# Attention layer on eight cores: key rotations, logarithms, sines and late bias steps issued at other places

## The chip, the cores and the metric

The kernel runs on all 8 cores of one Trainium2 chip, one program on each, with no traffic between the cores. The time is in device microseconds (us) of the slowest core; lower is better. Cores 0 to 3 lie on one die, cores 4 to 7 on the other.

## The reference

What is computed, all in fp32, for one sequence of 2048 rows of 128 (16 heads of 64):

```python
x = L0_attn_x                                  # (1, 2048, 128)
qkv = (x @ qkv_w.T).reshape(1, S, 3, 16, 64)
q, k = rope(q, cos(pos * freqs), sin(pos * freqs)), rope(k, ...)
scores = einsum('bhqd,bhkd->bhqk', q, k) / 8
kb = -max(bias_p, .01) * log1p(max(bias_a, .01) * abs(pos_k - pos_q))
attn = softmax(scores + kb)
x = layernorm(x + (attn @ v) @ out_w.T)
x = layernorm(x + x @ sign(ffn_weight).T)
```

`rope` turns each half of a head's 64 columns against the other half with the cosines and sines of the positions.

## The kernel before

**Tiles and units.** Each core owns 256 of the 2048 query rows and computes the keys and values of all rows itself. The heads are worked in 8 pairs. A pair has two units, one for each 128 query rows, so there are 16 units, u = 0 to 15 (pair = u // 2). A unit has two steps of scores: step i = 2u covers one half of the 2048 keys, i = 2u + 1 the other, for both heads h of the pair.

**What happens to a unit.**
- `score(i)` on TensorE writes four banks of PSUM (`sc_ps`). It waits until the biases of step i - 1 have been added, since there is only one set of these banks.
- `bias_and_maximum(i, h)` on VectorE adds the logarithm of the distance, which lies in `toe`, and takes the maximum (L585, L593). For the first unit of a pair, `bias` waits until the logarithm of head n = 2 * pair + h has been written (`logged`, n + 3).
- `exponential(u, h)` on ScalarE (L779).
- `turn_squares(u, h)` on VectorE transposes blocks of 32 by 32 (L607), then SyncE's queue moves the blocks to their places with 16 DMAs (`move(u)`, L284).
- `times_v(u)` on TensorE (L428, into `o_ps`), ScalarE copies the result (L787), `project_out(u)` (L438) multiplies by the output weights, and `residual(u, h)` on VectorE adds it (L626).

**What feeds them.** TensorE projects keys, values and queries of later pairs inside the loop (`loop_job`, L372, L375, L379); ScalarE empties each of the three `g_ps` banks with a copy (`empty(job)`, L717, L740, L743). In an odd unit u up to 7 the jobs are V, K, V, K, Q; in an even one V, K, V, K; from unit 9 on only V, V. ScalarE also makes the table `log(1 + a * distance)` of a head (`logarithm(n)`, L766) in a ring of three buffers. In an odd unit u it makes heads u + 4 and u + 5.

**The rotation.** The keys and queries of a pair are rotated by GpSimd: first `rotate(queue, pair)` (L244 to L251) swaps partitions into the tile `rot` with four DMAs, after all of the pair's keys are copied and after the pair before has been rotated (`k_added`); then GpSimd multiplies, multiplies and adds (L354, L355, L358), twice over. The four DMAs stand in ScalarE's instruction stream, except those of pair 1 and pair 3, which stand in SyncE's: for pair 3 behind `move(2)`.

**The order around the change.** Every engine runs its instructions in the written order. One turn u of the loop is:
- TensorE: `times_v(u)`, `score(2u + 6)`, the projections, `project_out(u)`, `score(2u + 7)`.
- ScalarE: exponential (u + 2, 0), copy of o, exponential (u + 2, 1), in an odd unit `logarithm(u + 4)`, the copies of the projections, in an odd unit `logarithm(u + 5)`, in an even one the rotation's DMAs.
- VectorE: bias of step 2u + 5 (both heads), the two transposes of unit u + 2, bias of step 2u + 6 (both heads), reciprocal, residual of unit u.

**The opening.** Pair 0 is rotated by VectorE. VectorE reduces the angles (L530 to L541); ScalarE takes sines (L749, L753, L754); VectorE makes cosines of them (L551 to L557); TensorE spreads both over the partitions (jobs TC, TS, TQ; L385 to L390) and ScalarE copies them to `rope_t`; VectorE then rotates (L564 to L567). ScalarE's copies of Q and QR (L740) wait for a scale that VectorE makes behind the angles (L548).

Of the kernel before, what the change touches and what calls it, by code (L numbers as in the profile page):

```python
# [18 lines left out]
Q = S // CORES  # L19
# [4 lines left out]
W = S // 4  # L24
# [9 lines left out]
UNITS = NPAIR * QT  # L34
# [23 lines left out]

FIRST = [("Q", 0), ("QR", 0)] + [(kind, 0, c) for c in range(4) for kind in ("K", "KR")]
TABLES = [("TC", 0), ("TS", 0), ("TC", 1), ("TS", 1), ("TQ",), ("TC", 2), ("TS", 2), ("TC", 3), ("TS", 3)]
OPENING = FIRST[:8] + TABLES + FIRST[8:]

# [22 lines left out]
def layer(nc, a):  # L87
    with ExitStack() as ctx:
# [167 lines left out]
        def _(sp):  # L256
# [18 lines left out]
            def move(u):  # L275

                if u >= UNITS - 1:
                    return
                sp.wait_ge(squares, 2 * u + 2)
                if u >= 2:  # L280
                    sp.wait_ge(pv_done, u - 1)
                for r in range(4):
                    for i in range(4):
                        sp.dma_start(pM[32 * r:32 * r + 32, u % 2, :, i].rearrange("p h n q -> p h (n q)"),  # L284
                                     prob_all[32 * i:32 * i + 32, u % 2, :, MV * r:MV * r + MV]
                                     ).then_inc(moved[u % 2][r // 2], 16)
# [19 lines left out]
            move(1)  # L306
            for u in range(UNITS):
                move(u + 2)
                if u == 0:
                    rotate(sp, 3)  # L310


            sp.wait_ge(k_added, 2 * (NPAIR - 1))
# [47 lines left out]
        def _(pe):  # L361
# [99 lines left out]
                nc.tensor.matmul(sc_ps[:, t, 0:DM], x1T[:, t, :], sgn, start=True, stop=True).then_inc(ffn_done, 1)  # L461

            pe.wait_ge(w_first_in, 16)
            pe.wait_ge(xqT_in, 16)
            for job in OPENING:
                if job[0] == "K":
                    pe.wait_ge(xT_in[job[2]], 16)
                if job == TABLES[0]:

                    pe.wait_ge(proj_out, 4)  # L470
                    for _ in range(3):
                        nc.tensor.matmul(sc_ps[:, 3], w_first[:, 0], xT[:, 0:W], start=True, stop=True)
                    pe.wait_ge(sel_in, 64)
                    pe.wait_ge(sel_done, 2)
                    pe.wait_ge(cosines, 6)
                    pe.wait_ge(sines, 6)
                project(job)
# [41 lines left out]
        def _(dve):  # L519
# [82 lines left out]
            def turn_squares(u, h):  # L602
# [3 lines left out]
                dve.wait_ge(exp_done, 2 * u + h + 1)  # L606
                vec.transpose(prob[u % 2][h], prob[u % 2][h]).then_inc(squares, 1)  # L607

            def invert(u):
                if u >= UNITS:  # L610
                    return
                r = u % RING
                dve.wait_ge(exp_done, 2 * u + 2)
                if u >= RING:
                    dve.wait_ge(y_added, 2 * (u - RING + 1))
                vec.reciprocal(inv_sum[:, r, :], row_sum[:, r, :]).then_inc(inv_done, 1)
# [21 lines left out]
            for u in range(-1, UNITS):  # L638
                for h in range(2):
                    bias_and_maximum(2 * u + 5, h)  # L640
                for h in range(2):
                    turn_squares(u + 2, h)
                for h in range(2):
                    bias_and_maximum(2 * u + 6, h)
                invert(u + 2)
                if 0 <= u < UNITS - 3:
                    residual(u, 0)
                    residual(u, 1)
# [50 lines left out]
        def _(act):  # L699
            sca = nc.scalar  # L700
            act.dma_start(ang, a["positions"][:, :]).then_inc(angle_in, 16)
            act.dma_start(w_first, a["w_first"][:, :, :]).then_inc(w_first_in, 16)
            act.dma_start(xqT[:], a["xqT"][:, :]).then_inc(xqT_in, 16)
            for c in range(4):
                act.dma_start(xT[:, W * c:W * c + W], a["xT"][:, W * c:W * c + W]).then_inc(xT_in[c], 16)

            def empty(job):
                n = number[job]
# [34 lines left out]
                        sca.activation(keys_of(to, job[2]), bank, ACT.Copy).then_inc(proj_out, 1)  # L743

            sca.preload_act_table_set("trig_and_small")
            for job in OPENING[:4]:
                empty(job)
            act.wait_ge(angles, 1)
            sca.activation(half_s, ang, ACT.Sin, scale=0.5).then_inc(sines, 1)  # L749
# [2 lines left out]
                rows = slice(32 * c, 32 * c + 32)  # L752
                sca.activation(tq_rhs[rows, Q + WQ * c:Q + WQ * c + WQ], ang[rows, W:EXT], ACT.Sin).then_inc(sines, 1)  # L753
            sca.activation(sin_q, ang, ACT.Sin).then_inc(sines, 1)  # L754
            for job in OPENING[4:]:
                empty(job)
            sca.preload_act_table_set("natural_log_exp_and_others")

# [67 lines left out]
            logarithm(3)  # L826
            for job in FILL[3][4:]:
                empty(job)
            rotate(act, 2)
            for job in FILL[4]:  # L830
                empty(job)
            logarithm(4)
            for job in loop_job[0]:
                empty(job)
            for u in range(UNITS):
                exponential(u + 2, 0)
                copy_output(u)
                if u == UNITS - 1:
                    row_away(0)
                exponential(u + 2, 1)  # L840
                if u % 2:
                    logarithm(u + 4)
                if u:
                    for job in loop_job[u]:
                        empty(job)
                if u % 2:
                    logarithm(u + 5)
                elif u and (u + 6) // 2 < NPAIR:
                    rotate(act, (u + 6) // 2)
                if u == UNITS - 3:  # L850
                    turned_away(0)
                    turned_away(2)
                if u == UNITS - 2:
                    turned_away(4)
                    turned_away(6)
                    sca.preload_act_table_set("sqrt_and_others")
                    deviation(0, 1)
# [57 lines left out]
```

## Time and profile before

| what | us |
|---|---|
| median of 3 runs (289.52 to 291.32) | 289.87 |
| the profiled execution's own time | 290.45 |
| its span on core 5, the slowest | 288.7 |
| spans of the other cores | 282.0 to 286.6, at clocks of 0.823 to 0.853 |
| TensorE, matmul busy on core 5 | 254.5 (88%) |
| VectorE busy | 192.0 (67%) |
| ScalarE busy | 160.4 (56%) |
| GpSimd busy | 117.4 (41%) |
| TensorE's share of the chain that ended last | 57% |

The profiled execution is 1.8 us longer than its span (what lies around the first and last instruction) and 0.58 us above the median. The rows further down give for each instruction or run of equal instructions its start in us from the start of the span, its duration in us, the engine (a q behind the name is that engine's DMA issue), the line of the kernel, the operation and its tiles, how many, and in brackets how long the engine stood idle before it and what ended that. A row can stand for several equal instructions; its duration is their sum.

### The profile page before, as it was taken

The numbers are of one execution on the slowest core, as the hardware profiler recorded it, in microseconds if no ns is written. First come the engines' busy times: TensorE is split into PE (matmuls) and PEld (weight loads), VectorE is DVE, ScalarE is ACT, GpSimd is POOL, SyncE is SP. The second block draws the span as 40 slices with busy tenths as digits, with TensorE's granted clock in tenths as the row PEclk, the third lists the DMA queues.
The fourth block names the chain that finished last, engine by engine and source line by source line (L and its number), as shares of the span: only waits on it lengthen the run. The fifth ranks groups of instructions, "written<-read, shape, count | busy, mean of one in ns | idle before, by whom it ended". The sixth has DMA issues, their size and how long they took to land.

```text
span 288.7 us, 4720 instructions; the slowest of 8 cores (282.0 to 288.7 us)
## 1 busy us (share of the span) xinstructions
PE 254.5 (88%) x1762; PEld 161.7 (56%) x1762; DVE 192.0 (67%) x297; ACT 160.4 (56%) x205; POOL 117.4 (41%) x56
## 2 busy tenths in 40 slices
PE   0999899969579999959999999999969797969991
PEld 0534346327346666637575757575647474746980
DVE  4928649754757687276858685867685867674255
ACT  1088878938308572476549654964574345343541
POOL 1800049705960398069507940695079300000000
PEclk9998888868868888868888888888877888698996
DMA  4993051899487986978398869785987584838100
GB/s 135 270 238 64 1 125 42 191 236 222 98 195 161 218 175 146 225 161 191 90 222 210 183 141 222 193 209 138 223 207 174 128 193 116 197 74 209 38 3 18
DMA packets 26599, 45.33 MB, mean 157 GB/s; under 512 B 5712, under 2 KB 8912, under 8 KB 25808
## 3 DMA queue, kind: packets, MB, share of 16 engines
q1 hardware_dynamic: 24608, 37.39, 56.1%
q10 hardware_dynamic: 1968, 7.64, 11.0%
q8 instruction: 14, 0.23, 0.3%
q14 instruction: 9, 0.07, 0.1%
HBM read 5.16 MB, written 0.13 MB: 18 GB/s over the span
## 4 chain that ended last, share of the span: by engine, by line
PE 57%; DVE 10%; ACT 8%; issue 7%; POOL 5%; SPq 5%; ACTq 3%; DMA 3%; DVEq 0%; POOLq 0%
PE o_ps L428 18%; PE sc_ps L408 16%; PE g_ps L375 8%; PE g_ps L379 8%; ACT prob_t L779 4%; SPq L284 4%; DVE prob_t L585 4%; ACTq L250 3%; DVE prob_t L607 2%; DMA rot_t<-raw_t 2%; POOL raw_t L358 2%; POOL raw_t L354 2%; POOL rot_t L355 2%; DVE prob_t L537 2%; PE g_ps L438 2%
## 5 line engine op out<-in xcount | busy, mean ns | idle before, releaser
L585 DVE CUSTOM_DVE_ANT_0 prob_t<-sc_ps,toe_t 128x1024 f32<-128x1024 f32 x64 | 76.4, 1212 | 35.6 <-PE sc_ps L408 35.6
L779 ACT ACTIVATE prob_t<-prob_t,neg_max_t,neg_p_t 128x2048 f32<-128x2048 f32 x30 | 62.7, 2090 | 58.3 <-DVE neg_max_t L593 35.5
L408 PE MATMUL sc_ps<-raw_t 64*128 64x512 f32 x256 | 81.0, 760 | 14.0 <-DVE neg_max_h_t L585 13.9
L607 DVE STREAM_TRANSPOSE prob_t<-prob_t 128x2048 f32<-128x2048 f32 x30 | 68.9, 2310 | 30.6 <-ACT prob_t L779 30.6
L354 POOL TENSOR_TENSOR raw_t<-raw_t,rope_t_t 128x1152 f32<-128x1152 f32 x14 | 37.0, 2642 | 101.0 <-DMA rot_t<-raw_t 75.3
L428 PEld LDWEIGHTS o_ps<-pM_t,v_t 128*64 128x64 f32 x1024 | 65.4, 155 | 15.1 <-issue 14.0
L428 PE MATMUL o_ps<-pM_t,v_t 128*64 128x128 f32 x1024 | 69.7, 303 | 0.0
L408 PEld LDWEIGHTS sc_ps<-raw_t 64*128 64x128 f32 x256 | 28.1, 227 | 41.2 <-issue 39.8
L379 PEld LDWEIGHTS g_ps<-wv_t,xM_t 128*128 128x128 f32 x256 | 36.4, 218 | 19.3 <-issue 19.3
L379 PE MATMUL g_ps<-wv_t,xM_t 128*128 128x128 f32 x256 | 39.5, 310 | 0.0
L375 PE MATMUL g_ps<-xT_t,wk_t 128*128 128x512 f32 x56 | 34.5, 721 | 3.8 <-ACT v_t L717 2.9
L358 POOL TENSOR_TENSOR raw_t<-raw_t,rot_t 128x1152 f32<-128x1152 f32 x14 | 36.9, 2632 | 1.1
L355 POOL TENSOR_TENSOR rot_t<-rot_t,rope_t_t 128x1152 f32<-128x1152 f32 x14 | 37.0, 2642 | 0.0
L766 ACT ACTIVATE toe_t<-dist_t,a_all_t 128x2176 f32<-128x2176 f32 (+2 forms) x18 | 34.0, 1901 | 0.0
L743 ACT ACTIVATE raw_t<-g_ps 128x512 f32<-128x512 f32 x31 | 18.4, 596 | 14.2 <-PE g_ps L375 9.8
L717 ACT ACTIVATE v_t<-g_ps 128x512 f32<-128x512 f32 x32 | 18.5, 593 | 11.8 <-PE g_ps L379 11.6
L375 PEld LDWEIGHTS g_ps<-xT_t,wk_t 128*128 128x128 f32 x56 | 10.7, 225 | 10.0 <-issue 5.2
L626 DVE SCALAR_TENSOR_TENSOR y_t<-g_ps,inv_sum_t,y_t 128x128 f32<-128x128 f32 x32 | 11.1, 347 | 7.6 <-PE g_ps L438 6.9
L438 PEld LDWEIGHTS g_ps<-wo_t,o_sb_t 64*128 64x128 f32 x64 | 5.7, 209 | 9.4 <-issue 8.8
L787 ACT ACTIVATE o_sb_t<-o_ps 128x128 f32<-128x128 f32 x16 | 4.3, 271 | 11.8 <-PE o_ps L428 11.8
L438 PE MATMUL g_ps<-wo_t,o_sb_t 64*128 64x128 f32 x64 | 8.6, 348 | 2.0 <-ACT v_t L717 1.1
L593 DVE TENSOR_SCALAR neg_max_t<-neg_max_h_t,p_all_t 128x1 f32<-128x1 f32 x32 | 8.7, 273 | 1.2
(96 smaller groups left out, 131.9 us busy)
## 6 DMA issues: line engine op xcount, KB each, us to landing
pM_t<-prob_t SPq DMA_DIRECT2D x240, 128.0 KB, 2.4
rot_t<-raw_t ACTq DMA_DIRECT2D x20, 288.0 KB, 5.9
rot_t<-raw_t SPq DMA_DIRECT2D x8, 144.0 KB, 2.7
rot_t<-raw_t SPq DMA_DIRECT2D x4, 288.0 KB, 4.5
xT_t<-xT ACTq DMA_DIRECT2D x4, 256.0 KB, 6.6
dist_t<-distances SPq DMA_DIRECT2D x1, 576.0 KB, 10.1
v_t<-wv SPq DMA_DIRECT2D x2, 256.0 KB, 10.4
dist_t<-distances SPq DMA_DIRECT2D x1, 512.0 KB, 12.7
```

The costliest lines, as they stand in the source:

```text
L354: nc.gpsimd.tensor_tensor(r, r, half_of(cos_t, half), ALU.mult).then_inc(pool_step, 1)
L355: nc.gpsimd.tensor_tensor(t, t, half_of(sin_t, half), ALU.mult).then_inc(pool_step, 1)
L358: nc.gpsimd.tensor_tensor(r, r, t, ALU.add).then_inc(k_added, 1)
L375: mm = nc.tensor.matmul(bank, w, xT[:, W * job[2]:W * job[2] + W], start=True, stop=True)
L379: mm = nc.tensor.matmul(bank[:, P * i:P * i + P], xM[:, P * n:P * n + P], wv[:, P * job[1]:P * job[1] + P], start=True, stop=True)
L408: mm = nc.tensor.matmul(sc_ps[:, 2 * h + c], k[rows, qt, HALF:HK], k[rows, half, W * c:W * c + W], start=True, stop=True)
L428: mm = nc.tensor.matmul(o_ps[D * h:D * h + D, 0:P], v_sb[pair % V_RING][:, n, D * h:D * h + D], pM[:, u % 2, h, :, n, :], start=(n == 0), ...
L438: nc.tensor.matmul(general(("O", u, h))[:, 0:DM], o_sb[u % 2][rows, :], wo[rows, u // 2, :], start=True, stop=True).then_inc(out_done, 1)
L585: vec.tensor_tensor_reduce(prob[u % 2][h][:, HALF * half:HALF * half + HALF], sc_ps[:, 2 * h:2 * h + 2].rearrange("p a b -> p (a b)"), toe ...
L607: vec.transpose(prob[u % 2][h], prob[u % 2][h]).then_inc(squares, 1)
L766: sca.activation(toe[n % TOE_RING][:, c0:c1], dist[:, c0:c1], ACT.Ln, scale=a_all[:, n:n + 1], bias=1.0).then_inc(logged, 1)
L779: sca.activation(to, source, ACT.Exp, bias=neg_max[:, u % 2, h:h + 1], scale=neg_p[:, 2 * (u // 2) + h:2 * (u // 2) + h + 1], accum_out=ro ...
```

## The change

Five edits, with the same arithmetic:

1. The opening projects keys 0 ahead of the queries, `xqT` is loaded behind the first part of `xT`, ScalarE takes the sines behind two copies in place of four, and the three matmuls whose result nobody reads (L472) go, with their wait.
2. `rotate` of pair 2 stands behind the copies of K(3, 0), K(3, 1) and Q(3) on ScalarE.
3. `rotate` of pair 3 stands in the middle of `move(2)`, after 8 of its 16 DMAs.
4. `logarithm(4)` moves into unit 0, behind the exponentials; in every odd unit `logarithm(u + 4)` moves behind the copies, next to `logarithm(u + 5)`.
5. In units 9, 10 and 11 VectorE adds the bias of step 2u + 6 between the two transposes.

```diff
-FIRST = [("Q", 0), ("QR", 0)] + [(kind, 0, c) for c in range(4) for kind in ("K", "KR")]
+FIRST = [("K", 0, 0), ("KR", 0, 0), ("Q", 0), ("QR", 0)] + [(kind, 0, c) for c in (1, 2, 3) for kind in ("K", "KR")]
...
                 for r in range(4):
+                    if u == 2 and r == 2:
+
+                        rotate(sp, 3)
                     for i in range(4):
...
                 move(u + 2)
-                if u == 0:
-                    rotate(sp, 3)
...
             pe.wait_ge(w_first_in, 16)
-            pe.wait_ge(xqT_in, 16)
             for job in OPENING:
+                if job == ("Q", 0):
+                    pe.wait_ge(xqT_in, 16)
                 if job[0] == "K":
                     pe.wait_ge(xT_in[job[2]], 16)
                 if job == TABLES[0]:
-
-                    pe.wait_ge(proj_out, 4)
-                    for _ in range(3):
-                        nc.tensor.matmul(sc_ps[:, 3], w_first[:, 0], xT[:, 0:W], start=True, stop=True)
                     pe.wait_ge(sel_in, 64)
...
+            def between(u):
+
+                return UNITS - 7 <= u < UNITS - 4
...
-                for h in range(2):
-                    turn_squares(u + 2, h)
+                turn_squares(u + 2, 0)
+                if not between(u):
+                    turn_squares(u + 2, 1)
                 for h in range(2):
                     bias_and_maximum(2 * u + 6, h)
+                if between(u):
+                    turn_squares(u + 2, 1)
                 invert(u + 2)
...
-            act.dma_start(xqT[:], a["xqT"][:, :]).then_inc(xqT_in, 16)
             for c in range(4):
                 act.dma_start(xT[:, W * c:W * c + W], a["xT"][:, W * c:W * c + W]).then_inc(xT_in[c], 16)
+                if c == 0:
+                    act.dma_start(xqT[:], a["xqT"][:, :]).then_inc(xqT_in, 16)
...
-            for job in OPENING[:4]:
+            for job in OPENING[:2]:
...
-            for job in OPENING[4:]:
+            for job in OPENING[2:]:
...
-            rotate(act, 2)
             for job in FILL[4]:
                 empty(job)
-            logarithm(4)
+            rotate(act, 2)
...
                 exponential(u + 2, 1)
-                if u % 2:
-                    logarithm(u + 4)
-                if u:
+                if u == 0:
+                    logarithm(4)
+                else:
                     for job in loop_job[u]:
                         empty(job)
                 if u % 2:
+                    logarithm(u + 4)
                     logarithm(u + 5)
```

ScalarE in unit 1, before (L779 exponential, L787 copy of o, L766 logarithm, L717, L743 and L740 copies of projections):

```order
L779 ACTIVATE prob_t,row_sum_t<-prob_t,neg_max_t,neg_p_t 128x2048 [waits max_done]
L766 ACTIVATE toe_t<-dist_t,a_all_t 128x2176 [waits biased]
L717 ACTIVATE v_t<-g_ps 128x512 [waits proj_done]
L743 ACTIVATE raw_t<-g_ps 128x512 [waits scored,proj_done]
L717 ACTIVATE v_t<-g_ps 128x512 [waits proj_done]
L743 ACTIVATE raw_t<-g_ps 128x512 [waits proj_done]
L740 ACTIVATE raw_t<-g_ps,q_scale_t 128x2x128 [waits scored,proj_done]
L766 ACTIVATE toe_t<-dist_t,a_all_t 128x2176 [waits biased]
```

The same place in the changed kernel, whose line numbers are six higher (L785 exponential, L772 logarithm):

```order
L785 ACTIVATE prob_t,row_sum_t<-prob_t,neg_max_t,neg_p_t 128x2048 [waits max_done]
L723 ACTIVATE v_t<-g_ps 128x512 [waits proj_done]
L749 ACTIVATE raw_t<-g_ps 128x512 [waits scored,proj_done]
L723 ACTIVATE v_t<-g_ps 128x512 [waits proj_done]
L749 ACTIVATE raw_t<-g_ps 128x512 [waits proj_done]
L746 ACTIVATE raw_t<-g_ps,q_scale_t 128x2x128 [waits scored,proj_done]
L772 ACTIVATE toe_t<-dist_t,a_all_t 128x2176 [waits biased] x2
```

The logarithm of head 5 has moved from ahead of five copies to behind them.

VectorE in unit 9 of the changed kernel (L605 transpose, L583 bias; before, both transposes stood ahead of the two biases):

```order
L605 STREAM_TRANSPOSE prob_t<-prob_t 128x2048 [waits exp_done]
L583 ISA prob_t,neg_max_h_t<-sc_ps,toe_t 128x1024 [waits moved0_0,scored,logged]
L583 ISA neg_max_h_t 128x1
L583 ISA prob_t,neg_max_h_t<-sc_ps,toe_t 128x1024 [waits moved0_0,scored,logged]
L583 ISA neg_max_h_t 128x1
L605 STREAM_TRANSPOSE prob_t<-prob_t 128x2048 [waits exp_done]
```

The second transpose of unit 11, and with it the 16 DMAs of `move(11)` on SyncE's queue, now stand behind two biases that wait for a logarithm.

SyncE's queue in the changed kernel, `move(2)` with the rotation of pair 3 inside it:

```order
L287 DMA pM_t<-prob_t 32x2x512 [waits pv_done,squares]
L287 DMA pM_t<-prob_t 32x2x512 x7
L250 DMA rot_t<-raw_t 32x2304 [waits k_added,proj_out]
L250 DMA rot_t<-raw_t 32x2304 x3
L287 DMA pM_t<-prob_t 32x2x512 x8
```

Before, the four rows of L250 stood behind all sixteen of L284.

## Rows read from the trace of the kernel before

**Rows 1.** Cores: span and mean granted TensorE clock of the slowest.
```profile
core 5: 288.7 us, clock 0.815
```
**Rows 2.** Timeline, ScalarE, unit 1 (start, us, engine, line, operation, tiles, count).
```profile
89.30 2.08 ACT L779 ACTIVATE prob_t<-prob_t,neg_max_t,neg_p_t 128x2048 f32<-128x2048 f32 x1
...
91.38 2.10 ACT L766 ACTIVATE toe_t<-dist_t,a_all_t 128x2176 f32<-128x2176 f32 x1
...
95.90 0.60 ACT L743 ACTIVATE raw_t<-g_ps 128x512 f32<-128x512 f32 x1 [0.46 <-PE g_ps L375]
96.43 0.47 ACT L740 ACTIVATE raw_t<-g_ps,q_scale_t 128x256 f32<-128x256 f32 x1
96.80 2.10 ACT L766 ACTIVATE toe_t<-dist_t,a_all_t 128x2176 f32<-128x2176 f32 x1
```
**Rows 3.** Timeline, VectorE, unit 1: second transpose, second bias of step 8.
```profile
91.51 2.31 DVE L607 STREAM_TRANSPOSE prob_t<-prob_t 128x2048 f32<-128x2048 f32 x1 [0.82 <-ACT prob_t L779]
...
94.86 1.22 DVE L585 CUSTOM_DVE_ANT_0 prob_t<-sc_ps,toe_t 128x1024 f32<-128x1024 f32 x1
```
**Rows 4.** Timeline, TensorE: starts of units 1 to 4, and score 9.
```profile
84.47 4.61 PE L428 MATMUL o_ps<-pM_t,v_t 128*64 128x128 f32 x64
...
97.00 2.31 PE L408 MATMUL sc_ps<-raw_t 64*128 64x512 f32 x8
99.23 4.43 PE L428 MATMUL o_ps<-pM_t,v_t 128*64 128x128 f32 x64
...
113.15 4.43 PE L428 MATMUL o_ps<-pM_t,v_t 128*64 128x128 f32 x64
...
131.77 4.43 PE L428 MATMUL o_ps<-pM_t,v_t 128*64 128x128 f32 x64
```
**Rows 5.** Timeline, TensorE: two scores that came behind an idle time.
```profile
81.05 3.49 PE L408 MATMUL sc_ps<-raw_t 64*128 64x512 f32 x8 [4.57 <-DVE neg_max_h_t L585]
...
229.96 2.39 PE L408 MATMUL sc_ps<-raw_t 64*128 64x512 f32 x8 [2.00 <-DVE neg_max_h_t L585]
```
**Rows 6.** Timeline, SyncE's queue, GpSimd and ScalarE: rotation of pairs 2, 3, 4.
```profile
81.52 2.61 POOL L358 TENSOR_TENSOR raw_t<-raw_t,rot_t 128x1152 f32<-128x1152 f32 x1
...
90.83 3.45 SPq L250 DMA_DIRECT2D rot_t<-raw_t  x4
...
111.71 2.62 POOL L358 TENSOR_TENSOR raw_t<-raw_t,rot_t 128x1152 f32<-128x1152 f32 x1
...
114.42 4.75 ACTq L250 DMA_DIRECT2D rot_t<-raw_t  x4
119.28 2.10 ACT L779 ACTIVATE prob_t<-prob_t,neg_max_t,neg_p_t 128x2048 f32<-128x2048 f32 x1 [8.19 <-issue]
```
**Rows 7.** Timeline, the opening on ScalarE, VectorE and TensorE.
```profile
12.83 0.75 DVE L541 TENSOR_SCALAR prob_t<-prob_t 128x576 f32<-128x576 f32 x1
...
14.73 0.47 ACT L740 ACTIVATE raw_t<-sc_ps,q_scale_t 128x256 f32<-128x256 f32 x1 [9.38 <-DVE q_scale_t L548]
...
16.41 0.70 ACT L749 ACTIVATE prob_t<-prob_t 128x576 f32<-128x576 f32 x1
...
16.60 2.84 PE L472 MATMUL sc_ps<-xT_t,raw_t 128*128 128x512 f32 x6
...
19.48 1.20 PE L390 MATMUL sc_ps<-prob_t,sel_t 32*128 32x512 f32 x4
...
22.35 0.69 DVE L564 TENSOR_TENSOR raw_t<-raw_t,rope_t_t 128x512 f32<-128x512 f32 x1 [3.08 <-ACT rope_t_t L725]
```
**Rows 8.** Timeline, unit 9: logarithm 13 and score 25.
```profile
209.95 2.09 ACT L766 ACTIVATE toe_t<-dist_t,a_all_t 128x2176 f32<-128x2176 f32 x1
...
214.81 3.64 PE L408 MATMUL sc_ps<-raw_t 64*128 64x512 f32 x8 [1.57 <-DVE neg_max_h_t L585]
```
**Rows 9.** Windows: stretch, length, busy PE, PEld, DVE, ACT, POOL, PEclk, DMA, GB/s.
```profile
76.00:90.00 14.00, 9.44 (x82) 6.29 (x80) 9.80 (x15) 3.35 (x6) 8.05 (x4) 0.74 0.59 138
...
132.00:146.00 14.00, 14.00 (x110) 9.21 (x108) 10.78 (x16) 6.93 (x9) 8.78 (x4) 0.81 0.62 144
```

## The prediction

> **What bounds the kernel now.** I read the cores first: core 5 is the slowest with 288.7 us and has the lowest granted clock, 0.815 [rows 1]; the others end up to 6.7 us sooner with the same work. I argue on core 5. The windows come next: from unit 4 to unit 8 TensorE is busy without a break, 14.00 of 14.00 us at clock 0.81 [rows 9]. Then TensorE's timeline: a unit lasts from one start of L428 to the next. Unit 1 takes 99.23 - 84.47 = 14.8 us, unit 2 13.9 us, unit 3 18.6 us [rows 4]. TensorE's order sets the pace, and a wait in it is paid in full. So each edit is priced by what it does to the waits of TensorE: the one in unit 3, those in the opening, and new ones. The one to watch is `score(2u + 7)`, the last score of a unit, which may start only when both biases of step 2u + 6 have been added.
>
> **The logarithms behind the copies (edit 4).** The second bias of step 2u + 6 in an odd unit u belongs to a new pair: its head is n = 2 * pair + 1 = u + 4, and it waits for `logarithm(u + 4)` of the same turn. In unit 1 that is head 5. Before, that logarithm starts right behind the exponential at 91.38 and lasts 2.10, to 93.48 [rows 2]. VectorE comes to this bias at 94.86 [rows 3], behind its transposes, so the logarithm is early by 1.4 us. The bias ends at 96.08, and score 9 starts at 97.00 [rows 3, 4], 0.9 us later: TensorE has been busy with its projections up to then. All the cover there is amounts to 1.4 + 0.9 = 2.3 us.
>
> After, the logarithm stands behind V, K, V, K, Q. The copies can't come earlier than TensorE writes their banks: the last K copy starts at 95.90 after a wait for the matmul, the Q copy at 96.43, and the next instruction at 96.80 [rows 2]. So logarithm 5 runs from 96.80 to 98.90, in place of 91.38 to 93.48. The bias runs from about 98.95 to 100.2, and score 9 can start at about 100.3 in place of 97.00. TensorE stands idle for 3.2 us. The exponentials don't pay, since they are ahead of the copies; the transposes don't either, since VectorE does them before this bias, so `move` keeps its time. What is queued behind the bias on VectorE (reciprocal, residual) is small and needed only in the next unit. What is queued behind the score on TensorE is all of the next unit.
>
> Does the idle time cost more than itself? Score 7 came behind 4.57 us of idle time and took 3.49 us; score 27 came behind 2.00 us and took 2.39, the usual time [rows 5]. The clock that was granted in the stretch of the first is 0.74, against 0.81 where TensorE doesn't stop [rows 9]: part of it was at the lower of the two levels (1.2 GHz). Score 25 behind an idle time of only 1.57 took 3.64 [rows 8]. Two of these three are slow, so I add 3.49 - 2.39 = 1.1 us to each wait (bounds 0 and 3.64 - 2.39 = 1.25). One odd unit: 3.2 + 1.1 = 4.3 us. It happens in units 1, 3, 5 and 7, the ones whose jobs end with Q: 4 * 4.3 = **+17.2 us** (bounds 4 * 3.0 = 12.0, without a slow start, and 4 * 4.5 = 18.0). The copies that now run without a logarithm ahead of them bring nothing in these units: before, they already catch up with TensorE by the last K.
>
> `logarithm(4)` in unit 0 moves to a stretch where ScalarE waits for its next exponential, and head 4 is needed only in unit 1. I cost it at 0.
>
> **The rotations (edits 2 and 3).** In unit 3 of before, ScalarE's stream is blocked: it holds the DMAs of pair 4, which wait until GpSimd has finished pair 3 at 111.71 + 2.62 = 114.33. They are issued from 114.42, take 4.75, and only at 119.28 does the exponential start [rows 6]; TensorE pays with a unit of 18.6 us [rows 4]. Pair 3 was late because its own DMAs were issued at 90.83 [rows 6], behind all of `move(2)`. After, they stand eight issues ahead (an issue takes 0.6 us or more, so SyncE's queue is there by 86 at the latest), and wait for pair 2 on GpSimd, which ended at 81.52 + 2.61 = 84.13 [rows 6] and ends some 1.3 us later now that its DMAs stand behind three copies: near 85.4. That is 5.4 us earlier, so pair 3 would be done near 109. ScalarE comes to pair 4's DMAs at about 111.1, and later still once unit 1 is longer. The wait goes; unit 3 falls to a usual odd unit of 14.5: **-4.1 us** (bounds -3.3, the wait at ScalarE alone, 114.42 - 111.1, and -4.7). The second half of `move(2)` is issued some 4 us later and lands near 97, still ahead of unit 2's L428 at 99.23 [rows 4], which moves back by 4.3 itself. The cover is 2 us at least; cost 0.
>
> **The opening (edit 1).** Before, the sines start at 16.41, behind four copies, the first of which waited for the scale until 14.73 [rows 7]. The angles were ready at 12.83 + 0.75 = 13.58 [rows 7], so after, the first sine starts near 13.7, 2.7 us earlier. The first table matmul, which waits for sines and cosines, could start as much earlier, at 16.8 in place of 19.48; but TensorE ends its eight projections only at about 16.6, where the idle-filling matmuls began [rows 7], or 0.5 us later with the loads in the new order. So the tables start near 17.1, and no gap is left that the removed matmuls would have filled. ScalarE must still make two more copies ahead of the tables; by the sum of its pieces the first table copy moves from 20.7 to about 18.8, and VectorE's rotation from 22.35 [rows 7] to about 20.1. I take **-2.2 us** (bounds -1.0, if the first part of `xT`, twice the size of `xqT`, lands late, and -2.6).
>
> The Trainium skill, in TensorE: Matmul & The Clock Gate (Part 1: The HAM clock gate (the "warmup" mystery)), says that the array falls back to half its clock when it has been idle and must be kept active to stay at full rate, which speaks for the matmuls that are taken out. If that opened a gap and the four tables ran at half rate, the opening would gain about 1 us less; I see no gap.
>
> **The biases between the transposes (edit 5).** From unit 9 on TensorE has fewer projections; in unit 10 it waited 2.00 us for the bias [rows 5]. With the bias moved ahead of a transpose of 2.31 us [rows 3] that wait goes: -1.9. But in units 9 and 11 the bias meets the logarithm again, which stands behind V and V: logarithm 13 starts near 212.5 in place of 209.95 [rows 8], so score 25 starts near 216.0 in place of 214.81, +1.2, and score 29 in unit 11 near +1.7 with a slow start (+0.6). The second transpose and its `move` come 2 to 6 us later, which may cost unit 11 up to 1.5 us as the blocks land at about the time that TensorE asks for them. Sum: 1.2 - 1.9 + 2.3 + 0.4 = **+2.0 us** (bounds -2 and +4).
>
> **The sum.** On the profiled execution of 290.45 us: 17.2 - 4.1 - 2.2 + 2.0 = +12.9, so 303.4. It lay 0.58 us above the median of 289.87, so the forecast is 302.8 us, 4.5% slower. The bounds add up to 289.87 + 12.0 - 4.7 - 2.6 - 2 = 292.6 and 289.87 + 18.0 - 3.3 - 1.0 + 4 = 307.6.
>
> **The rivals.**
> - *The wait comes, the slow start doesn't.* If the score behind 3.2 us of idle time runs as score 27 did [rows 5], 4.4 us fall away: 298.4. For it stands that one row, against it the two slow ones. It is inside the range. 12%.
> - *The wait is absorbed, and the kernel is faster.* The place is `score(2u + 7)`: were the Q copy to end 3 us earlier, the logarithm would be ready in time, and only -4.1, -2.2 and about -2 would be left, 281.6 us. It decides from a Q copy that starts before 93.4 in unit 1; but it starts at 96.43 because TensorE's matmul ends just then [rows 2], and the change gives TensorE no reason to be earlier. 5%.
> - *The rotation inside `move(2)` turns into a stall.* If pair 2 on GpSimd is later than I think, SyncE's queue stands with half of unit 2's blocks unsent. From more than 6 us on, unit 2 pays: +3 us or more, 306. 5%.
> - *A released clock.* If breaks in TensorE's work raised the granted 0.81, the matmuls between the breaks would run faster and pay for the waits. At 1.0 in place of 0.81 a unit of 14.0 us would take 11.4, some 2.6 us less in each of a dozen units: near 272 us. The rows speak against it: the stretch with most idle time has 0.74, not more [rows 9]. The Trainium skill, in the same page (Seeing it yourself), names a limit of 13/16 of the full clock that a die takes on while three of its cores run dense matmuls, and that holds while the load lasts; the 0.81 agrees, and the load lasts here. 3%.
>
> **How the numbers follow.** Forecast 75%, the rivals 12, 5, 5 and 3%. About 1% is what a measurement of this kernel can tell from no change. Faster by over 1%: 0.06, from the second and fourth rival. Within 1%: 0.04, the low end of all the bounds together. Slower: 0.90. The range is 295 to 308 us: it holds the forecast, the rival without slow starts and the late rotation.
>
> **What would show it.** Right: in the changed trace, in units 1, 3, 5 and 7, both logarithms stand behind the Q copy; the second bias of step 2u + 6 starts within 0.1 us of the end of the first of them; score 2u + 7 shows an idle time of about 3.2 us ended by VectorE; these units last about 18.9 us and the even ones 14. Unit 3 has no wait before the exponential of 8 us. The first table matmul starts near 17. In unit 10 the idle time before score 27 is gone. Wrong: odd units near 14.5 us, a logarithm that ends before VectorE asks for it, a granted clock well over 0.81 in the loop, or blocks of unit 2 that land after TensorE waits for them.

## The result and the profile after

The changed kernel takes 305.74 us (median of 4, 305.11 to 310.82), the kernel before 290.04 (median of 4, 289.52 to 291.32): the ratio is 1.055, 95% interval 1.052 to 1.059. It is slower, by 15.7 us; the forecast was 302.8, and 295 to 308 as its range.

The medians are over all executions, the ratios leave out those in which one die was slowed down, and where that left too few for an interval only a median is given.

The page of the changed kernel on its slowest core, now core 4 (part 1, busy time and share), and from its part 5 the group of all scores:

```profile
span 303.8 us, 4708 instructions; the slowest of 8 cores (297.5 to 303.8 us)
...
PE 253.6 (83%) x1756; PEld 162.6 (54%) x1756; DVE 192.1 (63%) x297; ACT 162.2 (53%) x205; POOL 115.1 (38%) x56
...
L409 PE MATMUL sc_ps<-raw_t 64*128 64x512 f32 x256 | 84.4, 787 | 29.7 <-DVE neg_max_h_t L583 29.6
```

TensorE does the same work in almost the same busy time as before (253.6 and 254.5 us), but its share falls from 88% to 83%. The group of the scores in the page of before:

```profile
L408 PE MATMUL sc_ps<-raw_t 64*128 64x512 f32 x256 | 81.0, 760 | 14.0 <-DVE neg_max_h_t L585 13.9
```

The third figure behind the bar is the idle time ahead of the scores: 14.0 us in all before, 29.7 now, with VectorE's biases as what ended it. That is 15.7 us more, and four waits of 3.11 us, which the rows below show, are 12.4 of them.

Unit 1 on ScalarE, the place of [rows 2]:

```profile
91.42 0.47 ACT L746 ACTIVATE raw_t<-g_ps,q_scale_t 128x256 f32<-128x256 f32 x1
91.79 4.09 ACT L772 ACTIVATE toe_t<-dist_t,a_all_t 128x2176 f32<-128x2176 f32 x2
```

VectorE there, the place of [rows 3], with the two biases of step 8:

```profile
88.74 1.19 DVE L583 CUSTOM_DVE_ANT_0 prob_t<-sc_ps,toe_t 128x1024 f32<-128x1024 f32 x1
...
93.92 1.23 DVE L583 CUSTOM_DVE_ANT_0 prob_t<-sc_ps,toe_t 128x1024 f32<-128x1024 f32 x1 [3.99 <-ACT toe_t L772]
```

TensorE, the place of [rows 4]: scores 9 and 13, and the starts of units 2 to 6 (the L429 at 113.62 starts unit 3, an odd one):

```profile
95.31 3.79 PE L409 MATMUL sc_ps<-raw_t 64*128 64x512 f32 x8 [3.11 <-DVE neg_max_h_t L583]
99.02 5.12 PE L429 MATMUL o_ps<-pM_t,v_t 128*64 128x128 f32 x64
...
113.62 4.43 PE L429 MATMUL o_ps<-pM_t,v_t 128*64 128x128 f32 x64
...
129.28 3.79 PE L409 MATMUL sc_ps<-raw_t 64*128 64x512 f32 x8 [3.11 <-DVE neg_max_h_t L583]
133.00 5.18 PE L429 MATMUL o_ps<-pM_t,v_t 128*64 128x128 f32 x64
...
147.66 4.43 PE L429 MATMUL o_ps<-pM_t,v_t 128*64 128x128 f32 x64
...
167.04 5.22 PE L429 MATMUL o_ps<-pM_t,v_t 128*64 128x128 f32 x64
```

Read from top to bottom this is the loss of one odd unit and of the even one behind it. Both logarithms stand behind the Q copy. The first ends near 93.85, VectorE has stood still for 3.99 us in the middle of a step, and its second bias starts at 93.92. TensorE stands still for 3.11 us. The score behind it takes 3.79 us in place of 2.39, and the L429 behind that one 5.12 to 5.22 in place of 4.43: this second slow piece I had not counted. An odd unit lasts 133.00 - 113.62 = 19.4 us, an even one 14.7; before they lasted 14.6 and 13.9.

The window from the middle of unit 3 to the end of unit 7 has for the changed kernel (length, busy times, then granted clock), then the same window of the kernel before, then three short ones of the changed kernel around the wait of unit 3:

```profile
120.00:200.00 80.00, 69.82 (x454) 44.70 (x454) 48.51 (x69) 44.11 (x51) 40.52 (x16) 0.75 0.71 164
```
```profile
120.00:200.00 80.00, 78.16 (x561) 50.60 (x561) 59.75 (x85) 50.73 (x60) 47.11 (x18) 0.81 0.83 186
```
```profile
122.00:126.00 4.00, 3.75 (x18) 2.34 (x16) 2.41 (x3) 2.62 (x6) 4.00 (x2) 0.81 0.89 202
129.00:133.00 4.00, 3.71 (x8) 1.28 (x8) 0.81 (x5) 0.87 (x1) 4.00 (x3) 0.50 0.68 155
136.00:140.00 4.00, 4.00 (x42) 2.70 (x38) 2.51 (x2) 2.74 (x4) 1.25 (x1) 0.81 0.17 39
```

The clock is 0.75 where it was 0.81. It doesn't rise where TensorE has breaks, it falls: from 0.81 ahead of the wait to 0.50, the lower of the two levels, under the score and the start of the L429 behind it, and back to 0.81.

### The profile page after: what moved, and what is told of

It reads as the page before. It is cut to its first block, busy times and chain, and to the rows that moved or that the text cites. A ratio compares the mean times of both kernels' runs of the same rounds, so it can differ in the third digit from the quotient of the medians.

```text
span 303.8 us, 4708 instructions; the slowest of 8 cores (297.5 to 303.8 us)
## 1 busy us (share of the span) xinstructions
PE 253.6 (83%) x1756; PEld 162.6 (54%) x1756; DVE 192.1 (63%) x297; ACT 162.2 (53%) x205; POOL 115.1 (38%) x56
## 4 chain that ended last, share of the span: by engine, by line
PE 67%; ACT 8%; DVE 7%; SPq 7%; issue 6%; DMA 4%; ACTq 0%; DVEq 0%
PE sc_ps L409 22%; PE o_ps L429 21%; PE g_ps L380 9%; PE g_ps L376 8%; SPq L287 7%; ACT toe_t L772 5%; DVE prob_t L583 4%; DMA xT_t<-xT 3%; DVE prob_t L605 2%; ACT prob_t L785 2%; PE sc_ps L376 1%; DMA pM_t<-prob_t 1%; PE g_ps L439 1%; PE sc_ps L452 1%; PE g_ps L391 1%
## 5 line engine op out<-in xcount | busy, mean ns | idle before, releaser
L583 DVE CUSTOM_DVE_ANT_0 prob_t<-sc_ps,toe_t 128x1024 f32<-128x1024 f32 x64 | 77.0, 1214 | 56.5 <-PE sc_ps L409 36.2
L409 PE MATMUL sc_ps<-raw_t 64*128 64x512 f32 x256 | 84.4, 787 | 29.7 <-DVE neg_max_h_t L583 29.6
L785 ACT ACTIVATE prob_t<-prob_t,neg_max_t,neg_p_t 128x2048 f32<-128x2048 f32 x30 | 62.7, 2089 | 62.9 <-DVE neg_max_t L591 53.1
L605 DVE STREAM_TRANSPOSE prob_t<-prob_t 128x2048 f32<-128x2048 f32 x30 | 69.0, 2309 | 27.2 <-ACT prob_t L785 27.1
L429 PEld LDWEIGHTS o_ps<-pM_t,v_t 128*64 128x64 f32 x1024 | 67.7, 159 | 18.2 <-issue 17.3
L429 PE MATMUL o_ps<-pM_t,v_t 128*64 128x128 f32 x1024 | 72.0, 309 | 0.5 <-DMA pM_t<-prob_t 0.5
L409 PEld LDWEIGHTS sc_ps<-raw_t 64*128 64x128 f32 x256 | 28.9, 230 | 57.3 <-issue 56.2
L772 ACT ACTIVATE toe_t<-dist_t,a_all_t 128x2176 f32<-128x2176 f32 (+2 forms) x18 | 33.5, 1897 | 0.0
L376 PE MATMUL g_ps<-xT_t,wk_t 128*128 128x512 f32 x56 | 31.6, 664 | 1.5 <-ACT wv_t L726 1.5
L376 PEld LDWEIGHTS g_ps<-xT_t,wk_t 128*128 128x128 f32 x56 | 10.0, 214 | 6.7 <-issue 2.7
L376 PE MATMUL sc_ps<-xT_t,raw_t 128*128 128x512 f32 x4 | 3.8, 1094 | 9.4 <-DMA xT_t<-xT 9.4
```

The lines of the kernel that those rows point to most:

```text
L376: mm = nc.tensor.matmul(bank, w, xT[:, W * job[2]:W * job[2] + W], start=True, stop=True)
L409: mm = nc.tensor.matmul(sc_ps[:, 2 * h + c], k[rows, qt, HALF:HK], k[rows, half, W * c:W * c + W], start=True, stop=True)
L429: mm = nc.tensor.matmul(o_ps[D * h:D * h + D, 0:P], v_sb[pair % V_RING][:, n, D * h:D * h + D], pM[:, u % 2, h, :, n, :], start=(n == 0), ...
L583: vec.tensor_tensor_reduce(prob[u % 2][h][:, HALF * half:HALF * half + HALF], sc_ps[:, 2 * h:2 * h + 2].rearrange("p a b -> p (a b)"), toe ...
L772: sca.activation(toe[n % TOE_RING][:, c0:c1], dist[:, c0:c1], ACT.Ln, scale=a_all[:, n:n + 1], bias=1.0).then_inc(logged, 1)
L785: sca.activation(to, source, ACT.Exp, bias=neg_max[:, u % 2, h:h + 1], scale=neg_p[:, 2 * (u // 2) + h:2 * (u // 2) + h + 1], accum_out=ro ...
```

## The experiments

The kernels ran in three groups, each group on one chip with the kernel before beside it. The three chips differ: in the first group the kernel before takes 289.01 us, in the second 283.10, in the third 281.54. Times are compared within a group only. 

**First group: the logarithms, the rotations, and the slow start.**

`after_logs_ahead`: the changed kernel, its logarithms back.

```diff
                 else:
+                    if u % 2:
+                        logarithm(u + 4)
                     for job in loop_job[u]:
                         empty(job)
                 if u % 2:
-                    logarithm(u + 4)
                     logarithm(u + 5)
```

> The changed kernel with logarithm(u + 4) of the odd units ahead of the copies again; all else as changed. Theory A (the wait for the logarithm and the slow TensorE behind it is the whole loss, about 5.5 us for each of four pairs of units and some 1 to 2 us late): 305.7 - 22 = 281 to 285 us, with no idle time of 3.11 us ahead of scores 9, 13, 17 and 21. Rival B (the loss lies in the moved rotations or in the late biases, or in a lower granted clock of this run): stays above 295 us.

279.43 us (median of 4, 278.29 to 282.98) beside 289.01: by the medians 3.3% less than the kernel before. No score from 9 to 21 waits. Rival B is out: with this part of edit 4 undone, all the rest together is a gain, not a loss.

`before_logs_behind`: the kernel before, with that part of edit 4 alone.

```diff
-                if u % 2:
-                    logarithm(u + 4)
                 if u:
                     for job in loop_job[u]:
                         empty(job)
                 if u % 2:
+                    logarithm(u + 4)
                     logarithm(u + 5)
```

> The kernel before with only the logarithms of odd units behind the copies. Theory A: four waits of 3.1 us, each with slow matmuls behind it of 2 us and more, less the rotation wait of unit 3 that the longer unit 1 swallows (1 to 4 us): 305 to 310 us. Rival B: under 298 us.

310.97 us, ratio 1.078 (1.066 to 1.091), 22 us over the kernel before. TensorE's timeline on core 4, the waits of scores 9, 13 and 17:

```profile
96.29 3.78 PE L408 MATMUL sc_ps<-raw_t 64*128 64x512 f32 x8 [3.11 <-DVE neg_max_h_t L585]
130.37 3.78 PE L408 MATMUL sc_ps<-raw_t 64*128 64x512 f32 x8 [3.11 <-DVE neg_max_h_t L585]
164.46 3.78 PE L408 MATMUL sc_ps<-raw_t 64*128 64x512 f32 x8 [3.11 <-DVE neg_max_h_t L585]
```

The same 3.11 us and the same 3.78 us (3.79 in the changed kernel), with nothing else changed. The loss belongs to these few lines. It came out 1 us above what I expected.

This run shows one thing more. The rotations stand here where they stood before, and still the wait for pair 3 in unit 3 is gone. GpSimd and ScalarE on core 5, the place of [rows 6]:

```profile
106.63 2.64 POOL L358 TENSOR_TENSOR raw_t<-raw_t,rot_t 128x1152 f32<-128x1152 f32 x1
...
111.50 4.67 ACTq L250 DMA_DIRECT2D rot_t<-raw_t  x4
```

Pair 3 is done at 109.27, and ScalarE comes to pair 4's DMAs only at 111.50, since units 1 and 2 are longer. From the start of unit 1 to that of unit 9 core 5 needs 135.4 us here and 135.3 in the changed kernel.

`after_filled`: the changed kernel with work for TensorE in the wait. The five matmuls write columns of `o_ps` that nobody reads.

```diff
                 project_out(u)
+                if u % 2 and u < 8:
+                    for _ in range(5):
+                        nc.tensor.matmul(o_ps[:, P:P + 288], xT[:, 0:P], xT[:, 0:288], start=True, stop=True)
                 score(2 * u + 7)
```

> The changed kernel with five matmuls of 288 columns, whose result nobody reads, between project_out(u) and score(2u + 7) in units 1, 3, 5 and 7: TensorE works through the wait in place of standing still. Theory A with slow starts as a price of their own (score 3.78 in place of 2.39, L429 5.16 in place of 4.43): four times 2.1 us come back, 305.7 - 8.5 = 297 us. Rival C (the slow matmuls come from somewhere else, the bias and its reads for instance): stays at 305 to 306 us.

297.80 us (median of 6, 292.76 to 303.83) beside 289.01. The expected 297 was reckoned from 305.7, a time of another group, and the executions spread over 11 us: that the median lies near it shows little. The timeline shows more. Unit 3 of core 4:

```profile
123.73 3.24 PE L510 MATMUL o_ps<-xT_t 128*128 128x288 f32 x10
126.91 2.39 PE L409 MATMUL sc_ps<-raw_t 64*128 64x512 f32 x8
129.23 4.43 PE L429 MATMUL o_ps<-pM_t,v_t 128*64 128x128 f32 x64
```

The unit starts at 111.25 and score 13 at 126.91, 15.66 us later, exactly as long as without the fill (113.62 to 129.28). But the score takes 2.39 in place of 3.79 and L429 takes 4.43 in place of 5.18. An odd unit lasts 18.0 us in place of 19.4, an even one 13.9 in place of 14.7. So one wait costs 3.1 us of standing and 1.40 + 0.75 = 2.15 us of slow matmuls behind it. The granted clock of core 4 is 0.81 from 110 to 145 us. Rival C is out.

`before_rotations`: edits 2 and 3 alone, as in the change, with `logarithm(4)` at its old place behind the copies.

```diff
                 for r in range(4):
+                    if u == 2 and r == 2:
+                        rotate(sp, 3)
...
-                if u == 0:
-                    rotate(sp, 3)
...
-            rotate(act, 2)
             for job in FILL[4]:
                 empty(job)
+            rotate(act, 2)
             logarithm(4)
```

> The kernel before with only the rotations of pairs 2 and 3 moved. Theory A: pair 3 is done some 5 us earlier and ScalarE no longer waits for it in unit 3; 290 - 3.7 = 286 us, between 285 and 289. Rival D (the blocks of move(2) come too late, or the DMAs only swap one wait for another): 290 us or more.

286.33 us, ratio 0.994 (0.989 to 0.999): a gain of 0.1 to 1.1% by the ratio and 2.7 us by the medians, inside the expected 285 to 289. GpSimd and ScalarE on core 5, the place of [rows 6], and TensorE's start of unit 2:

```profile
104.32 2.63 POOL L358 TENSOR_TENSOR raw_t<-raw_t,rot_t 128x1152 f32<-128x1152 f32 x1
...
109.16 4.96 ACTq L250 DMA_DIRECT2D rot_t<-raw_t  x4
114.22 2.09 ACT L779 ACTIVATE prob_t<-prob_t,neg_max_t,neg_p_t 128x2048 f32<-128x2048 f32 x1 [5.09 <-issue]
```
```profile
95.97 5.74 PE L428 MATMUL o_ps<-pM_t,v_t 128*64 128x128 f32 x64 [1.95 <-DMA pM_t<-prob_t]
```

Pair 3 is done at 106.95, 2.2 us before ScalarE comes to pair 4's DMAs. In [rows 6] ScalarE had to wait for it. Unit 3 of core 5 lasts 14.7 us in place of 18.6. But rival D is right in part: unit 2 now waits 1.95 us for its blocks, half of which are sent behind the rotation, and its L428 takes 5.74 us in place of 4.43. All eight cores wait there, for 0.5 to 3.6 us, and none did before. One wait is swapped for a smaller one.

**Second group: the opening and the late biases.**

`before_opening`: edit 1 alone, with its diff as shown ahead of the prediction.

> The kernel before with only the opening changed (keys 0 ahead of queries, sines behind two copies, no matmuls that only fill). My working gave -2.2 us: 287.8 us. The changed kernel's trace has unit 1 starting 3.9 us earlier on core 4 and TensorE at its full 2.4 GHz up to 80 us. If that belongs to the opening (less TensorE work ahead of it), 285 to 286 us, with the early scores at 1.99 us; if it was chance of that run, 287 to 288.5.

281.93 us beside 283.10, ratio 0.994 (0.991 to 0.997). Unit 0 starts at 64.3 and 64.8 us on cores 4 and 5; in `before_between`, on the same chip and with the old opening, it starts at 66.9 and 67.9, so 2.6 and 3.1 us are won there in these executions. The full clock of the early scores is no work of the opening: it is there in kernels with the old one too, as in `before_logs_behind`. Unit 3 is long here, 20.3 us on core 4, and so it is in `before_between`, 20.3 us again. ScalarE on core 4, first here, then in `before_between`:

```profile
112.35 2.09 ACT L777 ACTIVATE prob_t<-prob_t,neg_max_t,neg_p_t 128x2048 f32<-128x2048 f32 x1 [10.93 <-issue]
```
```profile
115.16 2.09 ACT L783 ACTIVATE prob_t<-prob_t,neg_max_t,neg_p_t 128x2048 f32<-128x2048 f32 x1 [11.14 <-issue]
```

ScalarE stands longer than in [rows 6], where it is 8.19 us on core 5, but no longer than with the old opening on this chip. So the wait for pair 3 doesn't eat the gain of the opening: unit 9 still starts at 190.2 us on core 4, against 194.2 in `before_between`.

`before_between`: edit 5 alone, logarithms in time.

```diff
-                for h in range(2):
-                    turn_squares(u + 2, h)
+                late = UNITS - 7 <= u < UNITS - 4
+                turn_squares(u + 2, 0)
+                if not late:
+                    turn_squares(u + 2, 1)
                 for h in range(2):
                     bias_and_maximum(2 * u + 6, h)
+                if late:
+                    turn_squares(u + 2, 1)
```

> The kernel before with only the late biases between the transposes in units 9, 10 and 11, logarithms still ahead of the copies. Theory A: with the logarithm in time the bias comes a transpose earlier in all three units, TensorE waits 1.6 to 2.0 us less in each: up to 290 - 5 = 285 us. Rival E: the transposes that come later delay move, and its blocks come late at unit 11 or 14: 289 to 291 us.

279.83 us, ratio 0.987 (0.984 to 0.990). Theory A has the sign, not the size: 3.3 of 5 us. The profile shows a wait that eats part of the gain. TensorE on core 4, the last units:

```profile
246.90 4.34 PE L428 MATMUL o_ps<-pM_t,v_t 128*64 128x128 f32 x64
257.70 5.38 PE L428 MATMUL o_ps<-pM_t,v_t 128*64 128x128 f32 x64 [2.31 <-DMA pM_t<-prob_t]
```

Unit 14 waits 2.31 us for its blocks, and the matmuls behind the wait are slow again. It waits on seven of the eight cores, for 0.4 to 3.1 us; in the kernel before of the first result it waits on four, for 0.4 to 1.3 us. So rival E is right in part, with a price smaller than the gain. That the moves of the three late units pile up in SyncE's queue is my reading; no run takes them apart.

`after_ahead_no_between` is `after_logs_ahead` with

```diff
-                return UNITS - 7 <= u < UNITS - 4
+                return False
```

and `after_ahead_between_10` is `after_logs_ahead` with

```diff
-                return UNITS - 7 <= u < UNITS - 4
+                return u == UNITS - 6
```

> The changed kernel with the logarithms ahead and both transposes ahead of the biases everywhere: rotations, opening and logarithm(4) alone. If the late biases help once the logarithm is in time, 1 to 4 us slower than the same with them; if their moves come late, equal or faster. 284 to 287 us.

279.08 us, ratio 0.990 (0.985 to 0.995), below the expected 284 to 287 in us since this chip is quicker; the ratio is what to compare. Rotations and opening alone, 0.994 each, multiply to 0.988, inside the interval: they neither help nor hinder each other by more than this can tell. Here too unit 2 waits for its blocks on all eight cores, for 1.7 to 3.6 us.

> The changed kernel with the logarithms ahead and the bias between the transposes in unit 10 alone. If the three units act alike, it lies a third of the way from no unit to all three; if the moves pile up with three in a row, it is the fastest of them. 282 to 286 us.

274.45 us, ratio 0.969 (0.965 to 0.973): the fastest kernel of the study, 8.7 us under the kernel before. It is 4.6 us under the kernel with no such unit.

**Third group: the changed kernel beside its variants on one chip.**

> The changed kernel as it is, to stand beside the three others on one chip. All theories: some 5% over the kernel before, with idle times of 3.11 us ahead of scores 9, 13, 17 and 21.

286.67 us beside 281.54, ratio 1.014 (1.009 to 1.019). "Some 5%" is missed by far: the same kernel is slower by 1.4% here and by 5.5% on the chip of the first result. The wait is the same; TensorE's clock is not: the means of the eight cores lie at 0.92 to 0.93, where they were 0.80 to 0.83. Core 0, from the timeline and from a window:

```profile
93.12 3.45 PE L409 MATMUL sc_ps<-raw_t 64*128 64x512 f32 x8 [3.13 <-DVE neg_max_h_t L583]
96.50 3.71 PE L429 MATMUL o_ps<-pM_t,v_t 128*64 128x128 f32 x64
100.14 1.99 PE L409 MATMUL sc_ps<-raw_t 64*128 64x512 f32 x8
```
```profile
110.00:126.00 16.00, 12.52 (x100) 7.85 (x96) 10.10 (x15) 11.17 (x12) 9.06 (x4) 0.92 0.98 216
```

Here a score without a wait takes 1.99 us and L429 3.71, at a granted 1.00 (from 97 to 106 us), the full 2.4 GHz. The score behind the wait takes 3.45, 1.46 us more, but the L429 behind it is not slow. The odd units last 16.1 to 17.2 us and the even ones 12.9 to 14.0.

> Logarithm(u + 4) of the odd units ahead of the copies, all else as changed, now on the same chip as the changed kernel. Theory A (5.5 us for each of four pairs of units, 1 to 3 us more in units 9 to 11): 22 to 26 us faster than the changed kernel. Rival B: the first run of it had a lucky clock, and the difference is under 18 us.

277.12 us, ratio 0.983 (0.978 to 0.987). Beside the changed kernel that is 9.6 us, 3.3%, not the 22 to 26 that I expected, and under the 18 that I had given to rival B. Its reason was the lucky clock of one run; the four executions of the first group lay between 278.29 and 282.98, so it was not one. The cause holds: no score 9, 13, 17 or 21 waits 3.1 us for VectorE, and with the logarithm alone moved the kernel goes from 1.4% slower to 1.7% faster. The size is that of a higher granted clock, at which TensorE meets other waits. Core 0, units 2 and 3:

```profile
92.90 3.71 PE L429 MATMUL o_ps<-pM_t,v_t 128*64 128x128 f32 x64 [1.53 <-DMA pM_t<-prob_t]
...
116.60 1.62 PE L376 MATMUL g_ps<-xT_t,wk_t 128*128 128x512 f32 x2 [2.45 <-ACT v_t L723]
```

Unit 2 now waits 1.53 us for its blocks, of which half are sent behind the rotation of pair 3; all eight cores wait there, for 1.3 to 3.4 us. Unit 3 of core 0 waits 2.45 us for a copy of ScalarE, which has issued pair 4's DMAs from 104.0 to 109.5 and runs late behind them. Over units 1 to 8 the median of the cores is 109.4 us beside 120.4 in the changed kernel, 11 us less. In the first group it was 114.5 in `after_logs_ahead` beside 135.8 in `before_logs_behind`, 21 us less.

> Matmuls in the wait, on the same chip as the changed kernel. Theory A: the slow matmuls behind the wait (1.4 us in the score, 0.75 in L429) go, 4 times 2.1 = 8.5 us faster than the changed kernel; the odd units last 18.0 in place of 19.4 us. Rival C: within 3 us of it, because other matmuls run at the same total.

282.50 us, ratio 0.997 (0.993 to 1.001): under the changed kernel by 4.2 us by the medians and by 1.7%, 4.8 us, by the two ratios. Right in sign, some half of the size, and above the 3 us of rival C. The odd units last 15.66 us (three of four on core 0) in place of 16.1 to 17.2; the slow start is smaller here.

> Logarithms ahead and the bias between the transposes in unit 10 alone, beside the same with units 9, 10 and 11. If the moves that pile up behind three late transposes cost anything (unit 14 waited for its blocks in the changed kernel), 1 to 3 us faster than with all three; if each late bias helps, 1 to 3 us slower.

279.23 us (median of 6, 274.85 to 288.19), too far spread for a ratio, beside 277.12 for the kernel with all three late units. The times neither meet nor refute the expectation. In the traces the stretch from the start of unit 9 to the end lasts 81.7 us in the median of the cores with one late unit and 81.7 with three; without one, in `after_ahead_no_between` on the other chip, it lasts 85.1. As far as these traces go the gain lies in unit 10, and a difference between one late unit and three doesn't show. That either beats the kernel before has a ratio each (0.969 and 0.983).

## Why the prediction came out as it did

**The logarithms** were forecast as a wait of 3.2 us in units 1, 3, 5 and 7, a bias that starts right behind the first logarithm, and +17.2 us. The wait is 3.11 in each, and `before_logs_behind` shows that it belongs to this edit. The term was too small in one part: the slow matmuls behind a wait. I took 1.1 us from one score of the kernel before [rows 5]; the measured value is 1.40 in the score and 0.75 in the L429 behind it, 2.15 in all, which `after_filled` took away. That is 4 * 1.05 = 4.2 us more; with the wait 0.09 shorter the term comes to 4 * 5.26 = 21.0 us in place of 17.2. The rival without slow starts is refuted by the same rows, and so is the one in which the wait is absorbed.

**The rotations** were forecast at -4.1 us. On the core that I argued on, core 5, the stretch from the start of unit 1 to that of unit 9 went from 202.85 - 84.47 = 118.4 us to 213.98 - 78.67 = 135.3, as these two rows of its timeline after show:

```profile
78.67 3.71 PE L429 MATMUL o_ps<-pM_t,v_t 128*64 128x128 f32 x64
...
213.98 4.43 PE L429 MATMUL o_ps<-pM_t,v_t 128*64 128x128 f32 x64
```

That is +16.9, where 17.2 - 4.1 = +13.1 was forecast, and 21.0 - 4.1 is +16.9. So the wait of unit 3 did go. But it wasn't the moved rotations that took it away: `before_logs_behind`, without edits 2 and 3, goes from 118.4 to 135.4 on this core, +17.0. The logarithms' own waits in units 1 and 3 give GpSimd the time, and in the changed kernel the edits that I gave -4.1 to bring next to nothing in this stretch. On other cores there was less to lose: unit 3 of core 4 lasted 15.9 us before, that of core 5 18.6.

The second half of `move(2)` was put at a cost of 0, with a cover of 2 us at least. In the changed kernel no core waits for its blocks in unit 2, but only because unit 1 is longer. Where the logarithms are in time, in `before_rotations`, all eight cores wait, for 0.5 to 3.6 us. So the rival of a stall in `move(2)` didn't come true in the changed kernel, but its mechanism is there once the logarithms' wait is gone.

**The opening** was forecast at -2.2 us, with the tables near 17.1 and VectorE's rotation near 20.1. Core 5 after:

```profile
8.96 3.75 PE L376 MATMUL sc_ps<-xT_t,raw_t 128*128 128x512 f32 x4 [8.96 <-DMA xT_t<-xT]
...
17.42 1.13 PE L391 MATMUL sc_ps<-prob_t,sel_t 32*128 32x512 f32 x4
...
20.07 0.69 DVE L562 TENSOR_TENSOR raw_t<-raw_t,rope_t_t 128x512 f32<-128x512 f32 x1 [3.11 <-ACT rope_t_t L731]
```

The first table matmul came 2.1 us earlier than in [rows 7] and VectorE's rotation 2.3 us: on this core the term is right. Over the eight cores the rotation came 0.8 to 2.5 us earlier; core 4 has 1.4. But unit 1 starts 5.8 us earlier on core 5 and 3.9 on core 4. The rest of that is clock: in the kernel before the early scores took 1.99 us on cores 0, 1, 6 and 7, which start unit 1 at 80.6 to 81.5 us, and 2.39 on cores 2 to 5, which start it at 84.1 to 85.7. In the changed kernel they took 1.99 on all eight, and unit 1 starts at 78.1 to 80.2. The experiments show the same 1.99 with the old opening, so this doesn't come from the change.

**The late biases** were forecast at +2.0 us with the logarithm still in the way. From the start of unit 9 to the end it is 303.8 - 215.95 = 87.9 us on core 4, 1.6 more than before, and 1.7 more on core 5; the median of the eight cores is 0.4 more. Score 27 shows no idle time, as forecast; scores 25 and 29 wait 3.55 and 3.62 us; unit 14 waits for its blocks for 0.48 us, a unit that I had not looked at.

**The sum** came out near the mark partly by luck. On core 5, where I argued, the span grew from 288.7 to 301.5 us, +12.8 where +12.9 was forecast. It is made up otherwise: -5.8 up to unit 1 where -2.2 was forecast, +16.9 in units 1 to 8 where +13.1 was, and +1.7 from unit 9 on where +2.0 was. The slow matmuls that I had left out (3.8 us) were hidden by early matmuls at the full clock (3.6 us), which I had not foreseen either. That the whole kernel took 305.74 and not 302.8 comes from core 4, which is now the slowest: its span grew by 17.8 us, from 286.0, with -3.9 up to unit 1, +20.0 in units 1 to 8 and +1.6 behind.

**The rival of a released clock** is refuted as put: the breaks did not raise the clock of the loop; its stretch has 0.75 and not over 0.81, and in the third group the changed kernel's cores have 0.92 to 0.93 on the mean, like the kernel before. But its premise, that the granted clock decides what a wait costs, is right between chips. The Trainium skill's limit of 13/16 (TensorE: Matmul & The Clock Gate, Seeing it yourself) fits the 0.81 in the loop of before [rows 9]; by the stretches of the third group with a granted 1.00, under the same load on all eight cores, a load like this doesn't always meet it, and there the measurement decides.

## What to carry to other kernels

Before moving a step behind others on an in-order engine, find who waits for its result and how early it is now: this logarithm was early by 1.4 us, its consumer by 0.9, and it was moved by 5.4; the difference, 3.1 us, is the wait that was measured. A wait that two changes remove is won once, so price each with the other in place. A wait on a busy TensorE costs more than its length, here 3.1 us and 2.15 behind it, and a forecast of microseconds should say for which granted clock it holds. What stood beside the bad part of edit 4 was worth 1.7% (ratio 0.983) once that was undone, so take a bundle apart before it is dropped.

## What I had not expected of the hardware

- The matmuls behind a break of 3.11 us are slow: score 3.79 in place of 2.39, then L429 5.12 to 5.22 in place of 4.43. In unit 3 of core 4 the granted clock was 0.50 from 129 to 135 us, and TensorE went back to work at 129.28. With matmuls in the break both are at their usual time, and the clock stays at 0.81. Shorter breaks are not safe: in the kernel before the score behind 1.57 us took 3.64 [rows 8], and the one behind 2.00 us 2.39 [rows 5].
- The kernel before took 289.0, 283.1 and 281.5 us in the three groups, with granted clocks of about 0.85, 0.90 and 0.93 on the mean of its cores. The changed kernel beside it was 5.5% slower in the first result, where before took 290.0, and 1.4% in the third group. The clock also differs between the cores of one execution: in `after_logs_ahead` core 7 had 0.939 and took 268.1 us, core 5 0.856 and 276.1 us.
- Before unit 1 the scores took 1.99 us on some cores and 2.39 on others, in the kernel before within one execution. Why is open.
